# Shared expert's value product ahead of the sums and the down product at the end of a batch

### Which function is being tuned?

```python
deltaA = exp(delta[..., None] * A)                       # 16 states for each channel
dBu = delta[..., None] * Bm[:, :, None, :] * u[..., None]
h = dA_t * h + dBu_t                                     # scan along the sequence
y_t = einsum('bdn,bn->bd', h, C_t)
...
shared = (silu(g) * y) @ shared_down_w                   # y, g: the halves of x @ shared_gate_w
for e in range(E):
    out = out + combine[:, e:e+1] * _swiglu(xf, expert_gate_w[e], expert_down_w[e])
x = x + mamba(xn) + shared + out
```

### What was edited?

In the last period of each batch but the last, the shared expert's value product is issued after the gate products and before the sums and the down product, instead of behind them. All other periods keep their order; so does the very last period, whose value product already stood at its beginning.

```diff
@@ TensorE's loop over the periods
                 gate(x + 3)
             if n % 4 == 3:
                 gate(x + 4)
+            if i == N - 1 and n < NN - 1:
+                value(x + 1)
             if n % 2 == 1:
                 sums((n - 3) // 2)
             if n == NN - 1:
@@
                     down(x - 2)
             if n % 4 == 2:
                 gate(x + 4)
-            if n < NN - 1:
+            if i < N - 1:
                 value(x + 1)
```

### What did one profiled run look like?

How to read it: one execution, slowest core, us unless ns; L and a number is a source line. 1 busy time by engine, 2 the same in 40 slices (tenths; PEclk the granted TensorE clock), 3 DMA queues, 4 the chain that set the end, 5 groups by cost and what they waited for, 6 DMA issues and landing times.

```text
span 568.6 us, 8045 instructions
## 1 busy us (share of the span) xinstructions
PE 516.3 (91%) x2712; PEld 233.2 (41%) x2712; DVE 463.8 (82%) x661; ACT 338.7 (60%) x495; POOL 310.2 (55%) x336
## 2 busy tenths in 40 slices
PE   2998757999999999999999998998979999999985
PEld 1533112333333333333333333565555665656643
DVE  6397396899999999999999998787878868778721
ACT  2438778865575675676477630452147776767772
POOL 2000026699799997989979997459641211112110
PEclk9999658999999999999999999999999999999997
DMA  8321690453642535444341313739533314233000
GB/s 260 129 77 51 204 356 25 150 175 120 231 149 97 180 104 192 148 147 151 134 162 56 111 55 74 152 121 183 200 114 86 87 48 104 69 83 79 14 22 18
DMA packets 46974, 69.93 MB, mean 123 GB/s; under 512 B 5579, under 2 KB 23987, under 8 KB 46355
## 3 DMA queue, kind: packets, MB, share of 16 engines
q1 hardware_dynamic: 46774, 69.33, 39.3%
q0 software_dynamic: 160, 0.10, 0.1%
HBM read 57.09 MB, written 11.93 MB: 121 GB/s over the span
## 4 chain that ended last, share of the span: by engine, by line
PE 55%; DVE 19%; issue 14%; ACT 11%; DMA 1%; SPq 0%; DVEq 0%; ACTq 0%
PE bank L594 7%; PE bank L605 6%; PE bank L1200 6%; PE bank L618 6%; PE bank L1183 6%; DVE bank L812 5%; PE bank L1140 5%; PE bank L582 3%; DVE rowmax L1498 3%; PE bank L633 3%; PE bank L1115 2%; ACT dA L724 1%; ACT probs L1365 1%; DVE hid L1480 1%; DVE h L822 1%
## 5 line engine op out<-in xcount | busy, mean ns | idle before, releaser
L842 POOL TENSOR_TENSOR hC<-h,c_rep 128x1024 f32<-128x1024 f32 x64 | 151.1, 2361 | 98.4 <-DVE h L822 96.1
L822 DVE TENSOR_TENSOR_SCAN h<-dA,bank 128x1024 f32<-128x1024 f32 x64 | 146.3, 2286 | 5.1 <-issue 3.0
L1498 DVE TENSOR_REDUCE rowmax<-bank 128x1 f32<-128x384 f32 (+3 forms) x176 | 104.5, 635 | 27.5 <-PE bank L1140 27.1
L724 ACT ACTIVATE dA<-delta_rep,A 128x512 f32<-128x512 f32 (+1 forms) x128 | 81.9, 710 | 25.8 <-DVE h L822 25.6
L848 POOL TENSOR_TENSOR ffn_rows<-ffn_rows,w_rep 128x512 f32<-128x512 f32 x64 | 81.2, 1269 | 6.3 <-PE bank L618 6.3
L594 PE MATMUL bank<-xnP,gate_g 128*128 128x512 f32 x128 | 71.1, 639 | 10.8 <-ACT silu_g L734 10.7
L1365 ACT ACTIVATE probs<-bank 128x896 f32<-128x896 f32 x64 | 59.0, 921 | 36.4 <-PE bank L1183 35.3
L812 DVE TENSOR_TENSOR bank<-du_rep,bank 128x1024 f32<-128x1024 f32 x64 | 78.3, 1223 | 0.4 <-PE bank L582 0.4
L734 ACT ACTIVATE silu_g<-bank 128x512 f32<-128x512 f32 x68 | 38.8, 596 | 65.5 <-PE bank L594 65.3
L605 PE MATMUL bank<-xnP,gate_v 128*128 128x512 f32 x128 | 69.6, 627 | 5.9 <-DVE last_du L330 3.6
L618 PE MATMUL bank<-ffn_rows,down 128*128 128x512 f32 x128 | 68.5, 617 | 0.0
(11 more groups left out here) (172 smaller groups left out, 739.1 us busy)
## 6 DMA issues: line engine op xcount, KB each, us to landing
w_rep<-comb_dram SPq DMA_DIRECT2D x64, 256.0 KB, 3.1
delta_rep<-delta_dram SPq DMA_DIRECT2D x32, 256.0 KB, 3.9
du_rep<-du_dram SPq DMA_DIRECT2D x32, 256.0 KB, 3.6
c_rep<-c_dram SPq DMA_DIRECT2D x16, 256.0 KB, 3.4
q_rows<-q_stack SPq DMA_DIRECT2D x32, 96.0 KB
k_rows<-k_stack SPq DMA_DIRECT2D x32, 96.0 KB
q_free<-q_stack SPq DMA_DIRECT2D x32, 96.0 KB
q_stack<-qk_parts SPq DMA_DIRECT2D x4, 384.0 KB, 3.4
```

The costliest lines, as they stand in the source:

```text
L724: ins = nc.scalar.activation(dA[:, n % A_SLOTS, g, g:], delta_rep[:, r % REP_SLOTS, g, g:], ACT.Exp, scale=scale)
L822: nc.vector.tensor_tensor_scan(row(h[:, n % 2]), row(dA[:, n % A_SLOTS]), row(bank[:, DBU:DBU + 2, :]), 0.0, ALU.mult, ALU.add).then_inc(s ...
L842: nc.gpsimd.tensor_tensor(hC[:, n % C_SLOTS], h[:, n % 2], c_rep[:, q, :].unsqueeze(1).to_broadcast([P, 2, SEQ]), ALU.mult).then_inc(hC_do ...
L1498: nc.vector.reduce_max(rowmax[:, t % 2, i, heads[0]:heads[-1] + 1], src, AX_X).then_inc(max_done, 1)
```

### What were the times without the change?

| | |
|---|---|
| Median of 3 runs | 570.54 us (566.68 to 571.3) |
| Profiled execution, its own time | 570.57 us |
| Span in the profile | 568.6 us |
| TensorE (PE) busy | 516.3 us, 91% |
| VectorE (DVE) busy | 463.8 us, 82% |
| ScalarE (ACT) busy | 338.7 us, 60% |
| GpSimd (POOL) busy | 310.2 us, 55% |
| Mean granted TensorE clock | 0.971 |

### Did it help?

New time over old: 1.0048, so close to no change.

The change makes the kernel slightly slower: 573.6 us (median of 22 runs, 568.01 to 575.41) against 570.93 us (22 runs, 566.68 to 572.18). The ratio is 1.0048, 95% interval [1.0032, 1.0064], so 1.8 to 3.7 us.

A forecast was written before the change was run, and what follows sets the result against it. The prediction took VectorE and TensorE to pace each other, with the chain on TensorE up to a later value. Three times about +0.2 us, some +0.5 us, led to 570.9 us, range 567.8 to 573.0 us, within 1% at 0.93.

The forecast's parts named there:

- VectorE's wait for the shared value: Ahead of the shared hidden product at three batches' ends: 1.14 us idle, taken away by the change, 3.4 us at best.
- VectorE's lead: VectorE would be 1.1 us ahead after each batch's end, but only until the value where the chain passes from TensorE.
- the stall's length: At a batch's end TensorE, free at 148.89 us, stands still 0.7 us until the value can start near 149.6 us.
- TensorE's lag: After the stall everything on TensorE is 0.7 us later; short waits absorb some, 0.2 to 0.3 us a batch remain.
- The slower rival: None of the 0.7 us absorbed, as ScalarE's copies and silus hold the next gates too: three times 0.7 us, about 572.7 us.

### Why the prediction came out wrong

The change made the kernel 2.7 us (0.48%) slower, 573.6 us against 570.93 us. Forecast were 570.9 us, 0.4 us above the 570.54 us known then, and at most 573.0 us. (The forecast's own sum, three times 0.2 us or some 0.5 us, makes 571.0 us.)

The main cause is that TensorE stands still. With the value moved up it waits 0.72 us at each of three batches' ends until VectorE has used up the value before, with the sums and the down product behind it. With the value one place later, between the sums and the down product, the stall is gone and the kernel took 568.89 us, against 573.94 us for the changed kernel on the same chip. The stall costs twice: the place in the schedule, 0.51 us a batch and 1.5 us in all, and TensorE's clock, which in some executions falls to half right behind the stall, at some 1.65 us a time. The first part stands in both traces of the changed kernel; how often the second comes is known only in part.

1. Right: VectorE's wait for the shared value goes away (1.14 us of idle time before, none after), and, as forecast, it is handed on instead of won: 0.88 us ahead of the next hidden product (about 0.5 us was forecast), and 0.72 us four periods later, where the chain of waits passes from TensorE to VectorE. VectorE's lead is worth nothing, since up to there the chain that ended last runs on TensorE.

2. Right: the stall's length. From the time at which TensorE was free and the time at which the value's condition was met 0.7 us was worked out; 0.72 us was measured, in each trace that has it.

3. Mis-sized: the part of TensorE's lag that remains once its short waits for VectorE have absorbed the rest, said to be 0.2 to 0.3 us a batch, with some 0.5 us for the whole sum. It is 0.51 us a batch, 1.5 us in all. One number was off: TensorE loses more than its idle time. From the last gate product to the next batch's first value (start to start) it took 4.81 us before and 5.73 us after, 0.92 us more. Before:

```profile
147.84 1.13 PE L594 MATMUL bank<-xnP,gate_g 128*128 128x512 f32 x2
152.65 1.12 PE L605 MATMUL bank<-xnP,gate_v 128*128 128x512 f32 x2
```

After (the gate product starts at 145.92 us):

```profile
151.65 1.02 PE L605 MATMUL bank<-xnP,gate_v 128*128 128x512 f32 x2
```

TensorE's short waits for VectorE gave back 0.4 us of it, about as much as was estimated: at the value that hands over to VectorE the lag is still 0.52 us (22.35 us from that gate product before, 22.87 us after). The slower rival, that nothing at all is absorbed and three times 0.7 us are lost (572.7 us), isn't what the traces show. With the value put between the sums and the down product, where its condition is already met, there is no stall and the trace gains 0.46 us a batch. With the old order kept and only the wait added ahead of the sums, a batch loses 0.80 us where the clock holds (6.54 us against 5.74 us for its first period). So the stall makes the loss, and the order doesn't.

4. Left out, and as far as the runs show the reason that the range was missed: the clock. The prediction had TensorE's products at one speed; with 1.5 us for the lost place alone the time would be near 572.4 us, inside the range. In a second trace of the changed kernel the value behind the first stall took 1.95 us instead of 1.13 us, the granted clock was 0.50 from 151.0 to 154.0 us, and the batch's first period took 7.31 us instead of 5.68 us. That execution took 574.30 us, and its scan stage, from the first to the last product, is 3.2 us longer than that of the second trace of before (270.11 against 266.89 us): 1.5 us for the lost place and 1.6 us for this one stretch. With the wait alone added to the old order, two of three stalls ended so: 8.19 and 8.18 us against 6.54 us. Three of nine stalls, in the three traces that have them, drew it; of the twelve batch ends without a stall, in four traces, none did. (One of the three traces is of its kernel's slowest run, so the share in a usual execution may be smaller.) With the stall filled by a second, identical gate product the lost place stayed (5.68 and 4.87 us), the clock stayed at 1.00, and the kernel took 570.56 us, ratio 1.0011 [0.9989, 1.0034] to before. Of the fall of 3.0 us from 573.6 us, some 0.9 us lie in the traces at the program's last product, and they can't be put down to the fill.

The Trainium skill, in "TensorE: Matmul & The Clock Gate", section "What's actually happening", says that the clock has a half and a full level (1.2 and 2.4 GHz) and that activity releases the throttle; the granted clock of 0.50 behind the stalls agrees, and pairs of products there took 1.95 and 2.02 us instead of 1.13 us. Its section "A second HAM failure mode: psum-queue depth-cycling" tells of a kernel in which short idle times between groups of matmuls made the clock go back and forth. The case here is near to it but not the same: a single idle time of 0.72 us a batch, in an engine that was else busy.

What stays open: in the first trace of the changed kernel the slow stretch lay elsewhere, at the end of the scan stage (four matmuls in 3.68 us instead of 1.98 us), behind an idle time of 1.68 us that the kernel before has too. No run here ties that one to the change. Why one stall of 0.72 us draws a slow stretch and the next one doesn't isn't known. Nor is how the remaining 1.2 us of the median are shared between the two places, as there are two traces of the changed kernel, with one slow stretch each.

### What carries over to other kernels?

Moving a product ahead of others in an engine's fixed order is worth it only up to the point at which its own condition is met; in front of that point it turns the engine's whole queue into waiters, and the engine that was meant to be fed waits one step later. Look for the last place that is free of a stall: here, one slot further back (between the sums and the down product) the same move gained 0.46 us a batch in the trace instead of losing 0.51 us. On TensorE count a stall at more than its length: 0.72 us of idle time cost 0.92 us here, and behind three of nine such stalls the products ran at half clock, which cost 1.63 to 1.65 us more. Filling it with a harmless product can be cheaper than waiting: the time fell from 573.6 to 570.56 us, though not all of that is the fill's.

### Unexpected on the hardware

A stall of 0.72 us, with TensorE busy before and after, was followed in three of nine cases by a stretch at half clock that cost 1.63 to 1.65 us, more than twice the stall. The granted clock was still full during the stall and fell within half a microsecond after TensorE had gone on. At the end of the scan stage, 1.67 to 1.68 us of idle time were followed by a slow stretch, a value product later, in one of seven traces. The changed kernel was traced twice, once with the slow stretch at the first batch's end and once at the scan stage's end, so a single trace doesn't show where such a stretch falls in the next execution.
